# A perceiver block: the first attention rebuilt with stacked weighted values, means taken early, another order at its end, and x added in TensorE's banks

## What was changed

- The weighted values of a pair were four matmuls with 128 columns of weights (both heads) over 66 columns of values (both heads), of which half of the result was used. They are now eight, for each head with its own 64 columns of weights and 33 columns of values, and the second head's result goes to the lower 64 rows of the bank. The outputs of four pairs are then taken out by one instruction over 128 rows, not by two over 64.
- All copies of transposed weights are made by ACT, and all of the rest is seen by DVE, in seven pairs of pieces.
- The context of the second item is split in steps 1 and 2 of the loop, chunk by chunk; before, ACT split it ahead of the loop. The units of that item stand in another order, with values first, and beside other steps: none beside steps 2 and 10, the last beside step 11.
- The means and the uniform values are made in steps 2 to 5 with fp32r matmuls over high and low parts, and not with f32 ones in steps 10 to 13.
- x is added by a matmul with the identity into the bank of the projection. Norm 1 reads the banks, and x is copied from there afterwards.
- The loads of x and wq come earlier, those of wo, wout and wpj stand elsewhere, and PE's warming matmuls are 24 and not 9 at the start and one and not two in steps 13 to 15.

The diff, cut to its core (own(e) is the e-th 64 rows):

```diff
-        BESIDE = {0: [6], 1: [7], **{n: [n + 6] for n in range(2, 10)}}
...
-        SEEN_BESIDE_BY_ACT = {1: (2,), 2: (3,), 3: (4,), 4: (5,), 6: (8,), 7: (9,), 8: (12,), 9: (13,)}
-        SEEN_BESIDE_BY_DVE = {0: 0, 6: 6, 8: 10}
+        UNITS = [(kind, 0, u) for kind in ("keys", "values") for u in range(DC)]
+        UNITS += [("values", 1, 0), ("keys", 1, 0), ("values", 1, 1), ("values", 1, 2), ("keys", 1, 1), ("values", 1, 3), ("keys", 1, 2), ("keys", 1, 3)]
+        BESIDE = {0: 6, 1: 7, 3: 8, 4: 9, 5: 10, 6: 11, 7: 12, 8: 13, 9: 14, 11: 15}
+        SEEN_BESIDE = {0: 0, 1: 2, 3: 4, 5: 6, 6: 8, 8: 10, 10: 12}
+        SPLIT_BESIDE = {1: (0,), 2: (1, 2)}
...
-            for i in (1, 2):
-                sp.dma_start(wk_raw[:, :, WK_PARTS[i]], a["wk"][:, :, WK_PARTS[i]]).then_inc(wk_loaded[i], DMA)
+            sp.dma_start(wk_raw[:, :, WK_PARTS[1]], a["wk"][:, :, WK_PARTS[1]]).then_inc(wk_loaded[1], DMA)
             sp.dma_start(resid[:], a["x"]).then_inc(x_loaded, DMA)
+            sp.dma_start(wk_raw[:, :, WK_PARTS[2]], a["wk"][:, :, WK_PARTS[2]]).then_inc(wk_loaded[2], DMA)
             sp.dma_start(col_biases[:], a["col_biases"]).then_inc(cols_loaded, DMA)
+            sp.dma_start(wq[:], a["wq"]).then_inc(wq_loaded, DMA)
             sp.dma_start(wv_raw[:], a["wv"]).then_inc(wv_loaded, DMA)
-            sp.dma_start(wq[:], a["wq"]).then_inc(wq_loaded, DMA)
...
                     sp.wait_ge(*seen(i - RING))
-                sp.dma_start(rest[(i + 2) % RING][:], a["rest"][:, i * REST:(i + 1) * REST]).then_inc(rest_loaded[(i + 2) % RING], DMA)
-                if i == 8:
-                    sp.dma_start(wo[:], a["wo"]).then_inc(wo_loaded, DMA)
...
             for piece, last in zip(PIECES, (9, 9, 11, 12, 13, 13)):
                 sp.wait_ge(*seen(last))
-                if last > 10:
-                    sp.wait_ge(*seen(11))
                 sp.dma_start(wqkv[:, piece], a["wqkv"][:, piece]).then_inc(wqkv_loaded[piece], DMA)
-            sp.wait_ge(q_ready, 1)
+                if piece == PIECES[1]:
+                    sp.dma_start(wo[:], a["wo"]).then_inc(wo_loaded, DMA)
...
+            sp.wait_ge(scores_ready, PAIRS)
+            sp.dma_start(wout[:], a["wout"]).then_inc(wout_loaded, DMA)
             sp.wait_ge(scores_ready, B * PAIRS)
-            sp.dma_start(wout[:], a["wout"]).then_inc(wout_loaded, DMA)
+            sp.wait_ge(uniform_turned, 1)
+            for i in range(4):
+                sp.dma_start(wpj_raw[:, 4 * i:4 * i + 4, 0:D], a["wpj"][:, 4 * i:4 * i + 4, :]).then_inc(wpj_loaded[i], DMA)
             sp.wait_ge(piece_ready, 2)
             sp.dma_start(bfc_raw[:], a["b_fc"]).then_inc(bfc_loaded, DMA)
-            for i in range(4):
-                sp.dma_start(wpj_raw[:, 4 * i:4 * i + 4, 0:D], a["wpj"][:, 4 * i:4 * i + 4, :]).then_inc(wpj_loaded[i], DMA)
...
-            def see_rest(i):
-                k = seen(i)[1]
-                act.wait_ge(rest_loaded[(i + 2) % RING], (i // RING + 1) * DMA)
-                act.activation(rest[(i + 2) % RING][:], rest[(i + 2) % RING][:], ACT.Copy, scale=0.0,
-                               accum_out=nansum[:, B * PAIRS + k - 1:B * PAIRS + k]).then_inc(seen_by_act, 1)
...
             unit(0)
+            take_norm(0)
             unit(1)
-            take_norm(0)
             unit(2)
...
-            act.wait_ge(ctx1_loaded, DMA)
-            for c in range(CC):
-                act.activation(cth[1][:, c, :], ctx_raw[1][:, c, :], ACT.Copy, accum_out=ctxsum[:, c, 1:2]).then_inc(ctx_high, 1)
             def copy_turned(n):
                 act.wait_ge(turned, n + 1)
-                act.wait_ge(pv_ready, n - 1)
-                act.copy(probsT[n % 2][:], T_ps[n % 2][:]).then_inc(copied_by_act, 1)
+                if n >= 2:
+                    act.wait_ge(pv_ready, n - 1)
+                act.copy(probsT[n % 2][:], T_ps[n % 2][:]).then_inc(probs_copied, 1)
+            def high_context(c):
+                act.activation(cth[1][:, c, :], ctx_raw[1][:, c, :], ACT.Copy, accum_out=ctxsum[:, c, 1:2]).then_inc(ctx_high, 1)
...
             unit(5)
+            act.wait_ge(ctx1_loaded, DMA)
             for n in range(B * PAIRS):
                 exponentials(n)
-                if n > BY_SCALAR:
+                if n >= 1:
                     copy_turned(n - 1)
-                for w in BESIDE.get(n, ()):
-                    unit(w)
-                for i in SEEN_BESIDE_BY_ACT.get(n, ()):
-                    see_rest(i)
+                if n in BESIDE:
+                    unit(BESIDE[n])
+                for c in SPLIT_BESIDE.get(n, ()):
+                    high_context(c)
...
-            def copy_turned(n):
-                dve.wait_ge(turned, n + 1)
-                if n >= 2:
-                    dve.wait_ge(pv_ready, n - 1)
-                dve.tensor_copy(probsT[n % 2][:], T_ps[n % 2][:]).then_inc(copied_by_dve, 1)
...
                 b, half = g // 2, g % 2
                 dve.wait_ge(pv_ready, 4 * g + 4)
-                o = O_ps[g % 2][:, 0:8 * VW].rearrange("p (j e d) -> p j e d", j=4, e=2)
-                dve.reciprocal(rsum[:], o[:, :, 0, DH]).then_inc(sum_inverted, 1)
+                o = O_ps[g % 2][:, 0:4 * VW].rearrange("p (j d) -> p j d", j=4)
+                dve.reciprocal(rsum[:], o[:, :, DH]).then_inc(sum_inverted, 1)
                 dve.wait_ge(sum_inverted, g + 1)
-                for e in range(2):
-                    rows = slice(64 * e, 64 * e + 64)
-                    dst = outs[rows, b, half * P:(half + 1) * P].rearrange("p (h e) -> p h e", h=4)
-                    dve.tensor_tensor(dst, o[rows, :, e, 0:DH], rsum[rows].unsqueeze(2).to_broadcast((64, 4, DH)), ALU.mult).then_inc(out_taken, 1)
+                dst = outs[:, b, half * P:(half + 1) * P].rearrange("p (h e) -> p h e", h=4)
+                dve.tensor_tensor(dst, o[:, :, 0:DH], rsum[:].unsqueeze(2).to_broadcast((P, 4, DH)), ALU.mult).then_inc(out_taken, 1)
...
             for n in range(N):
                 if n + 1 < N:
                     maximum(n + 1)
-                if 0 < n <= BY_SCALAR:
-                    copy_turned(n - 1)
+                if n in SEEN_BESIDE:
+                    see_rest(SEEN_BESIDE[n])
                 clamp(n)
-                for w in BESIDE.get(n, ()):
-                    unit(w)
-                if n == 0:
-                    dve.wait_ge(ctx_high, 2 * CC)
-                    low(ctl[1][:], ctx_raw[1][:], cth[1][:], ctx_low)
+                for c in SPLIT_BESIDE.get(n, ()):
+                    dve.wait_ge(ctx_high, CC + c + 1)
+                    low(ctl[1][:, c, :], ctx_raw[1][:, c, :], cth[1][:, c, :], ctx_low)
+                if n in BESIDE:
+                    unit(BESIDE[n])
+                if n == 2:
                     dve.tensor_scalar(ctxmean[:], ctxsum[:], 1.0 / S, None, ALU.mult).then_inc(mean_ready, 1)
-                if n in SEEN_BESIDE_BY_DVE:
-                    see_rest(SEEN_BESIDE_BY_DVE[n])
+                    dve.wait_ge(mean_ready, 1)
+                    dve.tensor_copy(mean_parts[:, :, 0, :], ctxmean[:]).then_inc(mean_ready, 1)
+                    dve.wait_ge(mean_ready, 2)
+                    low(mean_parts[:, :, 1, :], ctxmean[:], mean_parts[:, :, 0, :], mean_ready)
+                    dve.wait_ge(ident_ready, 2)
+                    dve.tensor_tensor(both_parts[:], ident[0:2 * B, 0:B], ident[0:2 * B, B:2 * B], ALU.add).then_inc(mean_ready, 1)
                 if n % 4 == 2 and n > 4:
                     take_outputs(n // 4 - 1)
-                if n == 12:
+                if n == 4:
                     dve.wait_ge(uniform_summed, 1)
-                    dve.tensor_copy(uniform_rows[:], U[0][0:B, :]).then_inc(uniform_copied, 1)
+                    dve.tensor_copy(uniform_rows[:], O_ps[1][0:2 * B, :]).then_inc(uniform_copied, 1)
+                if n == 5:
+                    dve.wait_ge(uniform_turned, 1)
+                    dve.tensor_tensor(uniform[:], O_ps[1][:, 0:DC * B].rearrange("p (k b) -> p k b", k=DC), bv.unsqueeze(2).to_broadcast((P, DC, B)), ALU.add).then_inc(uniform_ready, 1)
                 if n == 14:
                     bias_outputs(0)
                     bias_outputs(1)
-                    dve.wait_ge(uniform_turned, 1)
-                    dve.tensor_tensor(uniform[:], U[0][:, DC * Q:DC * Q + DC * B].rearrange("p (k b) -> p k b", k=DC), bv.unsqueeze(2).to_broadcast((P, DC, B)), ALU.add).then_inc(uniform_ready, 1)
...
             for half in range(2):
-                cols = slice(half * D // 2, (half + 1) * D // 2)
                 dve.wait_ge(y_ready, half + 1)
-                dve.tensor_tensor(resid[:, cols], y_banks[half][:, 0:D // 2], resid[:, cols], ALU.add).then_inc(x_ready, 1)
-                dve.wait_ge(x_ready, half + 1)
-                half_statistics(resid[:, cols], half)
+                half_statistics(y_banks[half][:, 0:D // 2], half)
             moments_of_halves(1)
             dve.wait_ge(rstd_ready, 2)
-            normalise()
```

(107 more changed lines are left out.)

14 lines of the change are left out of this document (5 added, 9 removed).

## What the kernel has to compute

```python
x = x + xattn(layernorm(x), ctx)   # 16 heads of 32, 64 queries, 512 keys
x = x + attn(layernorm(x))         # 32 heads of 32 over the 64 rows, then a norm
x = x + ffn(layernorm(x))          # fake-quantised 512->2048->512 with low-rank parts
# xattn:
attn = softmax(clip(einsum('bhqd,bhkd->bhqk', q, k) * scale, -1e4, 1e4))
attn = where(any(isnan(attn)), 1/512, attn)      # any: over the whole batch of 16
out  = einsum('bhqk,bhkd->bqhd', attn, v) @ Wo + bo
```

## Baseline

| | |
|---|---|
| time, median of 3 runs | 165.77 us (163.98 to 166.48) |
| profiled execution | 164.88 us, span of its slowest core 163.1 us |
| spans of the eight cores | 159.0 to 163.1 us |
| PE busy | 151.8 us (93%) |
| DVE busy | 116.0 us (71%) |
| ACT busy | 97.6 us (60%) |
| DMA | 36.72 MB, mean 225 GB/s |
| PE clock by cores | 0.979 to 1.000 |

### Profiler output for the unedited kernel

One profiled execution on the slowest core, in us unless ns is written; L12 is line 12 of the kernel. 1 busy time (PEld: TensorE's weight loads), 2 busy tenths in 40 slices (PEclk: granted clock), 3 DMA queues, 4 the chain that ended last, 5 costly groups with the idle time before them and its releaser, 6 DMA issues.

```text
span 163.1 us, 2770 instructions; the slowest of 8 cores (159.0 to 163.1 us)
## 1 busy us (share of the span) xinstructions
PE 151.8 (93%) x1064; PEld 124.5 (76%) x1064; DVE 116.0 (71%) x216; ACT 97.6 (60%) x173; POOL 21.9 (13%) x27
## 2 busy tenths in 40 slices
PE   7696899799999999699999999999999999899993
PEld 7454697588888888565997769998647889778992
DVE  0447869899888997574564489835939949999543
ACT  3456759759999881886360041114589899893500
POOL 8201000000000000000000053000824531700000
PEclk9999999999999999999998799999999999999999
DMA  4899999955999979999999999889971000000001
GB/s 111 154 297 346 330 344 328 334 208 167 273 272 323 343 281 294 297 303 344 350 321 338 352 340 346 273 225 354 345 289 57 0 0 0 0 4 0 0 0 64
DMA packets 8884, 36.72 MB, mean 225 GB/s; under 512 B 868, under 2 KB 2404, under 8 KB 7112
## 3 DMA queue, kind: packets, MB, share of 16 engines
q1 hardware_dynamic: 8872, 36.55, 69.3%
HBM read 36.29 MB, written 0.26 MB: 224 GB/s over the span
## 4 chain that ended last, share of the span: by engine, by line
issue 50%; PE 36%; DMA 5%; DVE 4%; SPq 2%; POOL 1%; ACT 0%; POOLq 0%
PE banks L1063 9%; PE banks L1192 5%; DMA resid<-x_dram 5%; PE banks L1169 5%; PE banks L1071 4%; PE banks L1134 4%; DVE stats L583 1%; PE banks L1116 1%; PE banks L1091 1%; PE banks L930 1%; PE banks L1182 1%; PE banks L1104 1%; PE banks L924 1%; POOL rstd L363 1%; SPq L302 1%
## 5 line engine op out<-in xcount | busy, mean ns | idle before, releaser
L363 POOL TENSOR_TENSOR rstd<-variance,power 128x1 f32<-128x1 f32 x4 | 3.3, 821 | 95.9 <-DVE variance L590 95.9
L976 PE MATMUL banks<-vals,probsT 128*128 128x66 f32 x128 | 16.2, 267 | 0.0
L406 ACT ACTIVATE rest<-rest 128x1792 f32<-128x1792 f32 x8 | 13.6, 1703 | 3.2 <-DMA rest<-rest_dram 3.0
L976 PEld LDWEIGHTS banks<-vals,probsT 128*128 128x128 f32 x128 | 15.6, 192 | 0.0
L1063 PE MATMUL banks<-xnT,wqkv 128*128 128x128 f32 x128 | 14.7, 276 | 0.0
L930 PE MATMUL banks<-ones 128*128 128x128 f32 x88 | 13.6, 309 | 1.0 <-DVE ones L624 1.0
L1063 PEld LDWEIGHTS banks<-xnT,wqkv 128*128 128x128 f32 x128 | 14.4, 192 | 0.1
L930 PEld LDWEIGHTS banks<-ones 128*128 128x128 f32 x88 | 12.6, 220 | 2.3 <-issue 1.1
L655 DVE TENSOR_REDUCE rawmax<-banks 128x1 f32<-128x512 f32 x16 | 11.0, 690 | 3.4 <-PE banks L958 3.2
L612 DVE SCALAR_TENSOR_TENSOR keys<-banks,col_biases,keys 64x512 fp32r<-64x512 f32 x16 | 12.0, 750 | 1.9 <-ACT keys L414 1.4
L915 PE MATMUL banks<-cth,wkh 128*128 128x512 f32 x24 | 10.6, 444 | 2.4 <-DVE ctl L604 1.6
(11 more groups left out here) (175 smaller groups left out, 343.8 us busy)
## 6 DMA issues: line engine op xcount, KB each, us to landing
rest<-rest_dram SPq DMA_DIRECT2D x14, 896.0 KB, 13.0
wqkv<-wqkv_dram SPq DMA_DIRECT2D x6, 1024.0 KB, 14.2
wfc_raw<-wfc_dram SPq DMA_DIRECT2D x4, 1024.0 KB, 23.1
wpj_raw<-wpj_dram SPq DMA_DIRECT2D x4, 1024.0 KB, 13.3
wout<-wout_dram SPq DMA_DIRECT2D x1, 2048.0 KB, 26.2
wq<-wq_dram SPq DMA_DIRECT2D x1, 1024.0 KB, 12.3
wo<-wo_dram SPq DMA_DIRECT2D x1, 1024.0 KB, 14.4
ctx_raw<-ctx_dram SPq DMA_DIRECT2D x3, 256.0 KB, 4.8
```

The source lines that it names most:

```text
L406: act.activation(rest[(i + 2) % RING][:], rest[(i + 2) % RING][:], ACT.Copy, scale=0.0, accum_out=nansum[:, B * PAIRS + k - 1:B * PAIRS + ...
L976: mm = pe.matmul(O_ps[g % 2][:, (j % 4) * 2 * VW:(j % 4 + 1) * 2 * VW], probsT[n % 2][:, c * P:(c + 1) * P], pair, start=(c == 0), stop=(c ...
```

## A guess before measuring

TensorE was taken to bound the first attention at 3.8 us a step, VectorE close behind. Savings less the split's delay, the step 4 wait and VectorE's load summed to about 4 us less: 161.8 us, range 158.5 to 165.5.

## Measured

Change in run time: +4.4%.

The changed kernel is slower: 171.15 us as the median of four executions (171.02 to 172.79) against 164.97 us of the kernel before in the same comparison. The ratio is 1.0435 with a 95% interval of 1.0374 to 1.0497. The profiled execution took 171.02 us and spans 169.1 us on its slowest core; the spans of the eight cores are 166.2 to 169.1 us.

What follows compares the result with a forecast made beforehand.

Steps and rivals of the forecast that it cites:

- The wait in step 4: First attention's loop: TensorE waits in step 4 for the copy of the uniform values behind a unit's, costing about 1 us.
- The weighted values: First attention: sixteen records take 0.55 us, saving 0.4 us a pair, about 3 us over eight TensorE-bound steps.
- The strongest way to the other side: VectorE and the in-order waits of steps 2 to 5 eat all of TensorE's gain: 165.5 us; chance of within 2%: 0.35.
- A step held at about 3.4 us by VectorE: First attention: four more looks at the rest against ten copies less hold a step there, so part of TensorE's gain isn't reached.
- Starting later by the split: Split inside the first attention's loop: the second item's units start later, with no unit in step 2, costing 2 us.
- The early means: Means: six fp32r matmuls replace three f32 ones of 1.02 us, saving some 1.5 us.
- x and wq earlier: Loads: wq, for which TensorE waited 0.66 us, and x come earlier, saving 1 us.
- The end: Additions leave the chain and taking out outputs and weighted values shortens: 1 us; recovered TensorE clock over 82 to 96 us: 0.5 us.

## Afterwards

### Why the prediction was wrong

The prediction was 161.8 us, faster than before; the changed kernel took 171.15 us, 1.0435 of the time before.

The main cause of the measured outcome is one wait of TensorE in step 4 of the first attention's loop, and the slow clock behind it. There TensorE turns the uniform rows, in its program's order, and nothing behind the turn in that program can run until VectorE has copied those rows out of the bank. VectorE does that behind the low keys of the same step's unit, these wait for the high keys on ScalarE, and ScalarE takes those out behind its copy of the turned weights. TensorE idled 3.65 us, the turn took 1.79 us, and the next step ran mostly at the lower of the two clock levels (granted clock 0.57 over 53.5 to 59.5 us): steps 4 and 5 took 15.2 us where they had taken 7.8 us. Across the eight cores the wait cost 3.7 us and the clock 1.5 to 3.1 us, as two runs separate them, one with the wait filled by matmuls of ones and one with the wait gone. With only the copy put ahead of the low keys, the kernel took 166.73 us, 1.009 of the time before.

The second cause is ScalarE's order. Having taken over all copies of turned weights, it makes each one ahead of the unit's keys, so the last keys come too late for the scores of steps 11 and 13 of that loop, where TensorE waited 1.26 us each. With ScalarE's order alone turned round, and the wait in step 4 still there, two executions took 167.2 and 167.6 us; with both mended 163.04 us, 0.9814 of the time before, where the changed kernel took 172.55 us on the same chip.

Point by point:

- **The wait in step 4, put at about 1 us.** This is the term that failed. The wait was seen, but only as one behind the unit. The chain behind it is 0.5 us of a copy, 1.4 us of high keys, 1.5 us of low keys (which begin only when both high halves are done) and 0.7 us of the rows' copy, each in a row of its own: 4.2 us from the end of the transposes, of which the weighted values hide 0.6 us. What idle time does to the clock behind it was left out; on the slowest core the turn took 0.7 us and step 5 2.4 us longer than with the copy put first.
- **Keys late for the scores of the last steps.** Not in the prediction at all. It counted VectorE's busy time per step and didn't follow how ScalarE's new copy delays the keys behind it. With ScalarE's order alone turned round, steps 9 to 13 took 14.95 us and not 16.90 us.
- **The weighted values, 0.4 us less a pair, 3 us in all.** The sign was right and the size wrong. From start to start a pair went from 0.81 us to 0.59 us, and the whole step only from 3.85 us to 3.75 us; alone, the stacking made the kernel 0.7% faster (ratio 0.9929), 1.2 us. One error was to take the duration of a merged row (1.00 us) for the time it holds TensorE. The other was the wait behind: in the kernel before, ScalarE stands still for a load ahead of the exponentials of step 10, and with the stacking alone TensorE waited for them 2.0 to 2.8 us on six of the eight cores, not 0.9 to 1.3 us on five. The 3 us were counted as if nothing but TensorE set the pace.
- **The strongest way to the other side, 165.5 us**, named the in-order waits of steps 2 to 5, which was the right place, but had them only eat the gain.
- **A step held at about 3.4 us by VectorE.** Not seen; steps 6 to 8 take 3.75 us with TensorE busy without a gap, so VectorE's load was no cause there. It showed later: in step 11 a look at the rest (2.02 us) stands ahead of the clamp that TensorE waits for, 0.47 us.
- **Starting later by the split, 2 us.** About right: at the start of step 4 the changed kernel was 0.64 us behind and one unit (2.05 us) short, but had the uniform values (1.39 us) done. TensorE waited 1.0 us for a clamp in step 2, which has no unit, and 0.34 us for the split context in step 3.
- **The early means, 1.5 us.** Right for the values: 1.39 us where three f32 matmuls had taken 2.85 us from start to start. Their turn was left out: with no wait ahead of it it takes 0.98 us, not 0.33 us.
- **x and wq earlier, 1 us.** The size was right: step 0 starts 0.9 us earlier in the mean of the eight cores (0.3 us between the two slowest). TensorE no longer waited for wq, while a part of wk came later (first used at 11.49 us and not at 10.02 us on the slowest cores). The start also has 24 warming matmuls in place of 9, and no run separates what each gave.
- **The end, 1 us and some of the clock.** Wrong, though the two slowest cores seem to bear it out (14.20 us from step 14 to the transposes of norm 1 against 15.66 us). At a clock of 1.00 this stretch takes 14.2 us and took 14.1 us before; and the clock didn't recover, since over 88 to 98 us it was at 0.83 on four cores and had been on two. From the first matmul with Wo to norm 1 it is 6.02 us against 6.45 us, but ahead of that the two matmuls that add x take 0.5 us each of TensorE. Adding x in the banks wasn't tried alone.

With both waits mended the kernel came to 0.981 of the time before, close to the 0.976 of the prediction's sum. That is partly luck. From step 0 to norm 1 seven of its cores take 62.6 us; the kernel before took 62.2 to 62.8 us on its three fastest cores, and 63.5 to 65.5 us on the five that waited longest in step 10 for ScalarE's exponentials, two of them with the clock at 0.83 at the end. The sum had this way 3 us shorter, and on cores that nothing holds up it isn't shorter at all. What was gained is the earlier start, which the prediction had, and that hardly a core is held up any more, now that ScalarE waits for no load of the rest, which it had not.

On the clock, the Trainium skill, page "TensorE: Matmul & The Clock Gate", section "What's actually happening", says that the throttled state is the default and that activity releases it. The traces agree: the granted clock fell behind 3.65 us of idle time, and stayed at 1.00 on all eight cores over the same stretch once matmuls of ones filled that wait. They don't show why it also fell on some cores near the end, where no wait was longer than 1.26 us.

### What to carry to other kernels

When a result has to go from TensorE through another engine and back, follow every queue it stands in, in program order, and add up the rows from the event that releases the first of them; a small instruction (0.67 us here) behind a long one on another engine's queue can stop the engine that sets the pace for several us. When work is moved from one engine to another to balance their busy time, put the part that others wait for first, and look at what now stands behind it. Read what a matmul group costs from the distance between starts, and never from the duration of a merged row. Before a stretch of the slowest core is set against one of another run, look whether the granted clock is the same in both, and what the other cores show: the 1.5 us gained at the end here were a difference of clocks.

### What the runs showed of the hardware

Filling TensorE's wait of 3.65 us with matmuls of ones kept the clock at 1.00 through the next 8 us on all eight cores, and yet the time didn't fall beyond its uncertainty (1.0326 against 1.0435 and 1.0387). Later the clock fell on some cores, to 0.80 or 0.90 over 71 to 88 us on four, and the slowest core sets the time.

Equal waits don't make the clock fall on every core. In the kernel with both waits mended, TensorE waited 0.2 to 0.4 us four times between 68 and 77 us, on each core alike; on one core the clock then fell to 0.80 over 82 to 88 us, with TensorE busy for all of that window, and on the seven others it stayed at 1.00.

The f32 matmuls of 64 weight columns over 33 columns with results that alternate between the two halves of the rows took 0.59 us for 16 records, 37 ns each. The second attention's, over 64 columns, take 35 ns, so fewer columns bought nothing. The Trainium skill, page "TensorEngine Tiling (Array Packing)", section "Key Properties", says that changing the tiling mode drains the engine. The 0.09 us more from the transposes to the stacked weighted values, and the 0.02 us more in the scores behind them, would fit that, but no run separates it.
